# A six-walk graph network kernel: four banks of group sums, a new order of the slots, x read by rank one walk later, a final stage in 128-column steps

### What is the reference?

```python
h = relu(layernorm(x)); x = x + graph_conv_twice(h)   # walks 0 and 1
h = relu(layernorm(x)); x = x + [h, mean_in(h)] @ W.T + b   # walk 2
h = relu(layernorm(x)); x = x + sage_twice(h)         # walks 3 and 4
h = relu(layernorm(x))                                # walk 5: messages on edges
m = gelu([h[src], h[dst], w] @ We1 + be1) @ We2 + be2
u = gelu([h, segment_sum(m, dst)] @ Wu1 + bu1) @ Wu2 + bu2
out = x + (layernorm(h + u) * gamma + beta)
```

### What does the change do?

Sums go to bank (group mod 4) instead of (group mod 3). The window clears its first bank at its start and its second after four of its eight products; the first needs the copies of two windows back, the second the first copy of the window before (new semaphore `ev_first`). Transposes and products get the remaining banks: one pair (5, 6) for walks 1, 2 and 4, bank 4 for transposes, and bank 7 holds four constant rows that VectorE reads from PSUM. The copy of x in rank order, which walk 0 stored to DRAM, is gone; the slots of walk 1 read x by rank. VectorE's row preparation is cut into six parts with lags of their own, its rows go to H, and the parts of all engines have other lags and places. In walk 5 the copy of the sums moves from VectorE to ScalarE, and ScalarE's normalising goes; VectorE does the final stage in 128-column steps.

```diff
-            def placed1(i, b):
-                g = 2 * i + b
-                sp.wait_ge(s_t1, g + (at(1, "t1") + 1))
+            staggered(sp, [(0, placed(1, tabs[1], T1, (s_t1, "t1"), st))])
+            def load2(i, b):
+                g = 2 * i + b
+                need(sp, s_row, g + (at(2, "row") - 1))
                 stand(sp)
-                to = spots(g)
-                for j, r in enumerate(to):
-                    sp.dma_start(tabs[1][ds(r, P), :], q(T1[:, b, :])[:, j, :]).then_inc(st[b], 16)
-                for j, r in enumerate(to):
+                for j, r in enumerate(spots(g)):
                     if isinstance(g, int) and g == GROUPS - 1 and j >= 2:
                         part = slice((j - 2) * (REST // 2), (j - 1) * (REST // 2))
-                        sp.dma_start(q(x_rank[g])[part, 2, :], rest(2)[part]).then_inc(sv[b], 16)
+                        sp.dma_start(q(XB[:, b, :])[part, 2, :], rest(2)[part]).then_inc(in_[b], 16)
                         continue
                     r = nc.s_assert_within(r, 0, (FULL - 1) * P, skip_runtime_bounds_check_because="the last two ranks are the last two blocks")
-                    sp.dma_start(q(x_rank[g])[:, j, :], a["x"][ds(r, P), :]).then_inc(sv[b], 16)
+                    sp.dma_start(q(XB[:, b, :])[:, j, :], a["x"][ds(r, P), :]).then_inc(in_[b], 16)
...
-            staggered(sp, [(6, whole_rows(2, states[2], T2, (s_t2, "t2"), sv)), (6, placed(2, tabs[0], T1, (s_t1, "t1"), st)), (1, load2)])
+            staggered(sp, [(1, load2), (5, placed(2, tabs[0], T1, (s_t1, "t1"), st)), (5, whole_rows(2, states[2], T2, (s_t2, "t2"), sv))])
...
                     need(act, ev_act, w + WINS * ph)
                     stand(act)
-                    copy(AG[:, ds(spot[2], W4)], banks[:, ds(spot[0], W4)])
+                    copy(AG[:, ds(spot[2], W4)], banks[:, ds(spot[0], W4)]).then_inc(ev_first, 1)
                     copy(AG[:, ds(spot[3], W4)], banks[:, ds(spot[1], W4)]).then_inc(ev_act, 1)
...
-            staggered(act, [(5, product(1)), (4, turned(1)), (3, normed(1, Z)), (0, sums(0))])
+            staggered(act, [(0, sums(0)), (2, turned(1)), (1, normed(1, Z)), (3, product(1))])
             settled(act, 1)
-            staggered(act, [(5, product(2)), (4, turned(2)), (3, normed(2, None)), (0, sums(1)), (2, deviations(2, (s_pre, at(2, "pre"))))])
+            staggered(act, [(4, normed(2, None)), (1, sums(1)), (4, turned(2)), (5, product(2)), (3, deviations(2, (s_pre, at(2, "pre"))))])
             settled(act, 2)
-            staggered(act, [(4, turned(3)), (3, normed(3, Z)), (0, sums(2)), (2, deviations(3, (s_pre, at(3, "pre"))))])
+            staggered(act, [(1, sums(2)), (3, deviations(3, (s_pre, at(3, "pre")))), (5, turned(3)), (3, normed(3, None))])
...
+            def copied6(i, b):
+                g = 2 * i + b
+                full_ = min(g + 2, WINS) if isinstance(g, int) else g + 2
+                act.wait_ge(ev_act, full_ + WINS * 5)
+                need(act, s_tr, g + (at(6, "tr") - 1))
                 stand(act)
-                for j in range(Q4):
-                    last = nc.scalar.activation(q(HO[:, b, :])[:, j, :], q(Z[:, b, :])[:, j, :], ACT.Identity,
-                                                scale=SC[:, b, j:j + 1], bias=BI[:, b, j:j + 1])
-                last.then_inc(s_nrm, 1)
+                copy(T1[:, b, :], held(i, b)).then_inc(s_pre, 1)
...
-                    need(pe, s_t1, g + (at(d, "t1") - 1))
+                    need(pe, s_t1, g + at(d, "t1") - (1 if d < 2 else 0))
                     if d in (2, 5):
-                        need(pe, s_t2, g + (at(d, "t2") - 1))
+                        need(pe, s_t2, g + at(d, "t2"))
                     for j in range(Q4):
                         lhs = q(HT[:, b, :])[:, j, :]
                         if d < 2:
-                            last = mm(q(ps[6 + b] if d == 0 else ps[4 + 2 * b])[:, j, :], lhs, w, start=True, stop=True)
+                            last = mm(q(ps[6 + b] if d == 0 else ps[5 + b])[:, j, :], lhs, w, start=True, stop=True)
                         else:
-                            half = ps[4 + 2 * b + j // 2][:, (j % 2) * 2 * P:(j % 2 + 1) * 2 * P]
+                            half = ps[5 + j // 2][:, (j % 2) * 2 * P:(j % 2 + 1) * 2 * P]
...
-                    need(pe, ev_act, w + WINS * ph)
-                    if unused is not None:
-                        unused(i, b)
-                    for k in range(2):
-                        mm(banks[:, ds(fresh_at[k], W4)], zero_h[:, 0:P], zero_h[:, :], start=True, stop=False, skip_group_check=True)
+                    sums_at = [nc.s_assert_within(x, 0, 15 * P, skip_runtime_bounds_check_because=why) for x in list(v[8:13]) + [x & 2047 for x in v[13:16]]]
+                    fresh_at = [nc.s_assert_within(x >> 16, 0, 3 * W4, skip_runtime_bounds_check_because=why) for x in (v[14], v[13])]
+                    need(pe, ev_act, w + (WINS * ph - 1))
+                    mm(banks[:, ds(fresh_at[0], W4)], zero_h[:, 0:P], zero_h[:, :], start=True, stop=False, skip_group_check=True)
...
                     for k in range(US):
+                        if k == US // 2:
+                            need(pe, ev_first, w + WINS * ph)
+                            mm(banks[:, ds(fresh_at[1], W4)], zero_h[:, 0:P], zero_h[:, :], start=True, stop=False, skip_group_check=True)
                         last = mm(banks[:, ds(sums_at[k], P)], OH[:, b * US + k, :], source[:, ds(rows_at[k], P)],
                                   start=False, stop=False, skip_group_check=True)
                     last.then_inc(win_done, 1)
...
-            staggered(pe, [(0, walk(0, copied(1, 6))), (4, products(1, w2[:, :])), (3, turn_rows(1, HO))])
-            staggered(pe, [(0, walk(1, copied(2, 6))), (4, products(2, wlT[:, :, :].rearrange("p k d -> p (k d)"))), (3, turn_rows(2, HO))])
-            staggered(pe, [(0, walk(2)), (3, turn_rows(3, HO))])
+            staggered(pe, [(0, walk(0)), (3, products(1, w2[:, :])), (2, turn_rows(1, HO))])
+            staggered(pe, [(0, walk(1)), (4, products(2, wlT[:, :, :].rearrange("p k d -> p (k d)"))), (3, turn_rows(2, HO))])
+            staggered(pe, [(0, walk(2)), (4, turn_rows(3, HO))])
...
+            def constants():
+                for row, what in ((lanes_p, lane), (b1_p, b1bc), (b2_p, b2bc), (lb_p, lbbc)):
+                    last = v.tensor_copy(row, what[:, :])
+                link(last)
...
-                    lanes = lane[:, :].rearrange("p (o d) -> p o d", o=1).broadcast_to([P, US, P])
+                    lanes = (lanes_p if ph in (0, 1, 2, 4) else lane[:, :]).rearrange("p (o d) -> p o d", o=1).broadcast_to([P, US, P])
...
+            def walked(d, col, bias):
+                marks = {}
+                def roots(i, b):
                     g = 2 * i + b
+                    dve.wait_ge(s_sd, g + (at(d, "sd") + 1))
+                    need(dve, s_ho, g + (at(d, "ho") - 1))
+                    marks["roots"] = chain.mark(v.reciprocal(SC[:, b, :], SD[:, b, :]))
+                def offsets(i, b):
+                    chain.after(marks["roots"])
+                    v.scalar_tensor_tensor(BI[:, b, :], MV[:, b, :, 0], -1.0, SC[:, b, :], ALU.mult, ALU.mult).then_inc(s_pre, 1)
+                def biased(i, b):
                     dve.wait_ge(in_[b], turns(d, "in", i) + TURN["in"][d])
-                    if bias is not None:
-                        link(v.tensor_tensor(q(XB[:, b, :]), q(XB[:, b, :]), four(bias), ALU.add))
+                    marks["biased"] = chain.mark(v.tensor_tensor(q(XB[:, b, :]), q(XB[:, b, :]), four(bias), ALU.add))
+                def summed_rows(i, b):
+                    g = 2 * i + b
                     summed(d - 1, g)
-                    need(dve, s_ho, g + (at(d, "ho") - (3 if d == 2 else 1)))
+                    if bias is None:
+                        dve.wait_ge(in_[b], turns(d, "in", i) + TURN["in"][d])
+                    else:
+                        chain.after(chain.made(0 if isinstance(g, int) else 1))
+                    need(dve, s_ho, g + (at(d, "ho") - 3))
                     if d in (3, 5):
-                        need(dve, sv[b], turns(d, "sv", i))
-                    into = Z4(i, b) if d == 2 else Z[:, b, :]
-                    link(scaled(i, b, col, lambda j: q(XB[:, b, :])[:, j, :], into))
-                    if d == 2:
-                        stand(dve)
-                    spread(d, b, into).then_inc(s_var, 1)
-                return do
+                        need(dve, sv[b], turns(d, "sv", i) - TURN["sv"][d])
+                    scaled(i, b, col, lambda j: q(XB[:, b, :])[:, j, :], Z4(i, b)).then_inc(s_row, 1)
+                def stats(i, b):
+                    dve.wait_ge(s_row, 2 * i + b + (at(d, "row") + 1))
+                    stand(dve)
+                    for j in range(Q4):
+                        last = v.bn_stats(ST[:, b, j, :], q(Z4(i, b))[:, j, :])
```

(91 more changed lines are left out.)

180 lines of the change are left out of this document (62 added, 118 removed).

### What did one profiled run look like?

One profiled execution on the slowest core, in us unless ns is written; L12 is line 12 of the kernel. 1 busy time (PEld: TensorE's weight loads), 2 busy tenths in 40 slices (PEclk: granted clock), 3 DMA queues, 4 the chain that ended last, 5 costly groups with the idle time before them and its releaser, 6 DMA issues.

```text
span 7158.6 us, 136722 instructions
## 1 busy us (share of the span) xinstructions
PE 4680.7 (65%) x23129; PEld 3360.1 (47%) x23130; DVE 3437.4 (48%) x11290; ACT 3081.5 (43%) x6571; POOL 3204.7 (45%) x3244
## 2 busy tenths in 40 slices
PE   4556666466656766566549999866666256666667
PEld 1133333355445655455436777645554244444444
DVE  7854444333226766466543333235554234555546
ACT  7933333144334554354433333324443134444446
POOL 0024444345545456445652334433445555555551
PEclk9877777699878998777769999989988677777778
DMA  2212222133333444355543444436665344444444
GB/s 75 75 44 66 66 66 66 40 98 102 99 92 116 139 138 129 121 183 176 169 141 118 132 134 137 126 111 191 193 188 169 119 121 132 139 146 138 139 140 141
DMA packets 1061001, 879.24 MB, mean 123 GB/s; under 512 B 134328, under 2 KB 866000, under 8 KB 1060924
## 3 DMA queue, kind: packets, MB, share of 16 engines
q1 hardware_dynamic: 960572, 697.60, 31.9%
q0 software_dynamic: 100352, 180.83, 9.6%
HBM read 491.13 MB, written 412.40 MB: 126 GB/s over the span
## 4 chain that ended last, share of the span: by engine, by line
SPq 24%; issue 22%; PE 17%; another core or an unknown queue 10%; ACT 4%; DVE 3%; DMA 1%; ACTq 1%; DVEq 0%; POOL 0%; POOLq 0%
PE banks L1002 5%; SPq L440 4%; SPq L401 4%; PE banks L965 4%; SPq L467 3%; SPq L433 2%; SPq L410 2%; SPq L283 2%; PE banks L991 2%; PE banks L990 2%; SPq L419 1%; SPq L310 1%; DVE ST L1070 1%; PE banks L956 1%
## 5 line engine op out<-in xcount | busy, mean ns | idle before, releaser
L965 PE MATMUL banks<-M,OH 128*128 x9408 | 1448.6, 314 | 375.7 <-issue 279.4
L564 POOL DMA_INDIRECT M<-table_a,six x1176 | 1201.8, 1022 | 1092.6 <-PE banks L965 647.0
L965 PEld LDWEIGHTS banks<-M,OH 128*128 128x128 f32 x9408 | 1358.4, 225 | 572.4 <-issue 547.7
L564 POOL DMA_INDIRECT M<-table_b,six x784 | 779.3, 994 | 911.7 <-PE banks L965 642.0
L653 ACT ACTIVATE AG<-banks x1176 | 633.8, 591 | 1241.6 <-remote 760.2
L1311 DVE TENSOR_TENSOR OH<-lane,dstrel 128x1024 f32<-128x1024 f32 x588 | 720.0, 1225 | 766.1 <-remote 393.3
L956 PE MATMUL banks<-zero_h 128*128 128x512 f16 x1176 | 407.0, 432 | 782.5 <-ACT AG L653 425.4
L559 POOL DMA_INDIRECT edges_by_block<-pack,pos_i x392 | 376.8, 961 | 854.2 <-DVE pos_i L1184 735.7
L653 ACT ACTIVATE T<-banks 128x512 f32<-128x512 f32 (+1 forms) x588 | 297.8, 524 | 982.3 <-DMA table_b<-T 319.2
L564 POOL DMA_INDIRECT M<-table_pairs,six x392 | 413.6, 1055 | 489.0 <-DVE ES L1395 368.9
L883 PE MATMUL banks<-ident,HO 128*128 128x128 f32 x2352 | 425.8, 311 | 224.7 <-issue 108.7
(11 more groups left out here) (270 smaller groups left out, 8026.6 us busy)
## 6 DMA issues: line engine op xcount, KB each, us to landing
XB<-state SPq DMA_DIRECT2D x392, 256.0 KB
state<-T SPq DMA_DIRECT2D x196, 256.0 KB
table_a<-T SPq DMA_DIRECT2D x784, 64.0 KB
state<-Z SPq DMA_DIRECT2D x196, 256.0 KB
h_turned<-HT SPq DMA_DIRECT2D x196, 256.0 KB
table_pairs<-T SPq DMA_DIRECT2D x392, 128.0 KB
M<-messages SPq DMA_DIRECT2D x98, 512.0 KB
XB<-in_x SPq DMA_DIRECT2D x390, 128.0 KB
```

Source lines behind the costliest of these rows:

```text
L564: nc.gpsimd.indirect_dma_start(out=M[:, slot, :], out_offset=None, in_=table, in_offset=bass.IndirectOffsetOnAxis(ap=idx, axis=0)).then_in ...
L965: last = mm(banks[:, ds(sums_at[k], P)], OH[:, b * US + k, :], source[:, ds(rows_at[k], P)], start=False, stop=False, skip_group_check=True)
```

### What were the times without the change?

| what | before |
|---|---|
| time, median of 3 (lowest to highest) | 7170.93 us (7166.94 to 7224.82) |
| profiled execution: its own time / span | 7160.37 / 7158.6 us |
| PE busy | 4680.7 us (65%) |
| DVE busy | 3437.4 us (48%) |
| POOL busy | 3204.7 us (45%) |
| ACT busy | 3081.5 us (43%) |
| mean granted clock of PE | 0.827 |
| DMA | 879.24 MB, mean 123 GB/s |

### What happened to the run time?

New time over old: 1.0185, so slower.

The changed kernel takes 7315.66 us (median; 7289.87 to 7338.17), the kernel before 7172.27 on the same chip: ratio 1.0185, 95% interval 1.0152 to 1.0218, so the change makes it slower by 1.85%. The profiled execution took 7328.27 us (span 7326.5). The experiments ran on other chips, on which the kernel before takes 6,995 to 7,020 us; there the changed kernel, run again, took 7175.14 us (ratio 1.0247, 1.0207 to 1.0287). Walks are therefore compared between runs at that speed.

A forecast was written before the change was run, and what follows sets the result against it. Engines waiting for one another, and the sync queue in walk 0, were taken as the limits. The walk forecasts plus 1,321 us of unchanged set-up sum to 6,611; some 70 added gives 6,680 us, between 6,400 and 7,000.

The forecast's parts named there:

- engines wait for one another: Walk 1, 8.1 us per step with TensorE busy 549 of 790 us: four banks hide most of the 425 us copy wait.
- 64 and 90 off these walks: Walks 3 and 4: forecast to fall from 1,034 to 970 us and from 860 to 770 us.
- 640 us forecast for 829: Walk 0, limited by the sync queue's eight row transfers per step: without x four remain, so 640 us.
- Nine transfers, about the burden of walk 0 before: 800 for 790: Walk 1: reading x there makes nine transfers per step, like walk 0 before, so 800 us where it took 790.
- forecast at 680 and 770: Walks 2 and 4: put at 680 and 770 us, from 771 and 860.
- forecast at 970: Walk 3, where TensorE is busy 956 of 1,034 us: put at 970.
- forecast at 1,430: Walk 5, 1,554 us: 128-column steps lengthen VectorE's work a little, but the ScalarE round trip goes, so 1,430.
- The way to a slower kernel: Single pair and nine transfers close a longer loop: 0.6 us more in some 300 steps, no gain, 7,350 us; slower 0.08.
- the 70 us that the forecast added for it: Walks with one pair of banks left: products must wait for both copies of the group before, some 70 us added.

### Why was the prediction wrong?

Forecast was a faster kernel, 6,680 us, with 0.85 for faster by over 1%. Measured was 7315.66 for 7172.27, slower by 1.85%. The experiments ran on chips where the kernel before takes some 7,010 us and the changed one took 7175.14; walks are compared there, each by one execution; the 78 us before walk 5's first product count there to walk 4, in the first times of 913 and 1,611 us to walk 5.

- **The limit of the walks.** The first step was that "engines wait for one another", and that most of TensorE's 425 us of waiting for the copies of the sums could be had back. This step failed. The wait did shrink to 193 us, and the walks got longer. With TensorE waiting for both copies again, as before the change, and nothing else altered, the changed kernel took 7193.17 us instead of 7175.14, no difference beyond chance: the shorter wait had gained nothing that can be seen. In walks 1, 2 and 4 the limit is the stream in which SyncE issues the transfers, some 30 to 38 instructions per step: in it SyncE waits for nobody, and about five times per step it stands still for 0.7 us while GpSimd issues its gathers (called a stretch here). This main cause of the missing gain is shown by two runs. With the loads of x in walk 1 and the stores of the turned rows in walks 2 and 4 issued from ScalarE's queue and not SyncE's, the changed kernel took 7025.72 us instead of 7175.14 (1.0019 and 1.0247 of the kernel before, each on its own chip), 76 us less in walk 1 and 66 in walk 4. With the gathers of walk 4 left out that walk fell from 957 to 710 us, as SyncE's instructions no longer stretched. For walk 2 it is less sure: with five instructions per step fewer on SyncE it fell by only 15 us, as more of the others were stretched. The Trainium skill bears on the first of these runs, on its page "DMA: Bandwidth & Descriptors", section "Issuing engines are not separate DMA queues": starting transfers from several engines saves only the time that a sequencer needs to start them, which it calls usually small beside the transfer. What was saved here, about 150 us of 7,175, agrees with the first half; how the time to start a transfer compares with the transfer itself was not measured.
- **The size of the gain.** Even a wait that was on the path could not have paid the forecast everywhere: of the 425 us walk 3 held 17 and walk 4 held 38, and the forecast took 64 and 90 off these walks.
- **Walk 0.** SyncE was named as its limit, rightly, and 640 us forecast for 829. It took 716. The stream halved (32.9 to 16.9 instructions per step) and SyncE now waits 2.17 us per step; the walk met another limit sooner than thought, which was not looked for.
- **Walk 1.** "Nine transfers, about the burden of walk 0 before: 800 for 790" was a term that was far off: it took 931. Four loads by rank in place of two plain ones make 7.7 instructions more per step, as each needs its address worked out in registers, and the step went from 7.42 to 8.79 us. The comparison with walk 0 before was a good one, the number drawn from it was not: counted in instructions, 37.7 for that walk's 32.9, the step would be 15% longer than its 7.62 us, and it was. With the copy by rank put back walk 0 went up by 108 us and walk 1 down by 102. So the gain of walk 0 was given back one walk later: this move is no saving, and no loss either.
- **Walks 2 and 4**, forecast at 680 and 770, took 822 and 913. To be faster they needed a shorter SyncE stream, and got none: 31.6 instructions per step for 30.8 in walk 2, 33.7 for 33.5 in walk 4. With the old slots of all engines, and the prepared rows in two fixed buffers again, walk 4 went from 957 to 930 us (915 before the change); walk 2 regained nothing beyond chance, and why it lost 33 is not settled.
- **Walk 3**, forecast at 970, stayed at 1,021: TensorE is busy 950 us there, and nothing of its work was taken away. The busy time of 956 of 1,034 before told that already.
- **Walk 5**, forecast at 1,430 since the round trip through ScalarE goes, took 1,611 for 1,554. With the final stage and its slots of before it took 1,474 us on the experiments' chips, where six runs of the changed stage took 1,484 to 1,511 and the kernel before 1,461. So the stage is probably part of the loss; which of its parts, and what the rest is, was not tried apart.
- **The way to a slower kernel** that was named, the single pair of banks and nine transfers per step, gave 7,350 us as 0.6 us more in each of some 300 steps. The time came close to it partly by luck: walk 1 alone lost 1.37 us per step, through the nine transfers, and walk 0 gained 90 us, where the 7,350 had no gain anywhere. The single pair was not put back alone; walk 1 with the copy by rank put back, and walk 4 with the old slots and rows, each stand 15 us above the kernel before with the pair still in place, so it hardly costs the 70 us that the forecast added for it.

So the net loss of some 160 us on the experiments' chips sits in walks 2, 4 and 5 (33, 42 and 50 us), with 27 in walks 0 and 1 together; it is explained in part for walks 4 and 5 and open for walk 2.

The Trainium skill would have pointed at the queue: "Perfetto Trace Analysis", section "What 'DMA-bound' means", lists the sequencer of the engine that issues as a limit of its own, to be seen as a track that is solid with DMA slices. Here the track was not solid: in walk 4 of the changed kernel the transfers took 3.6 us of a step of 8.69, each counted up to the start of the next instruction, and register instructions, semaphores and gaps the rest. That SyncE never waits was the better sign.

### What carries over to other kernels?

Before a wait between compute engines is shortened, look at the queue that issues their transfers: if it waits for nobody over the steady part of a loop, as it did here in four of six walks before the change, a shorter wait elsewhere may gain nothing. Count its instructions per step, those for addresses and semaphores included, as one counts an engine's busy time. Transfers that are moved to another phase of the same queue, or given addresses that have to be worked out, are paid again; here, issuing some of them from another engine's queue took some 150 us off.

### What did the runs show of the hardware?

SyncE's instructions stretched to 0.7 or 1.4 us while GpSimd issued indirect gathers, about five times per step of four gathers in walks 1, 2 and 4; without gathers, in walk 4, 0.03 times. Such stretches hit register and semaphore instructions as well as transfers. Whether GpSimd's making of the descriptors or the traffic of the gathers does it was not told apart. The kernel before took 7,172 us on one chip and 6,995 to 7,020 on four others. The difference was uneven: the time up to the first product was 1,330 and 1,278 us, walk 0 825 and 798, while walk 3, where TensorE is busy 92 to 94%, differed by 1% (1,029 and 1,018) and walk 2 hardly (769 and 767). So only ratios on one chip, or walks at one speed, may be compared.
